# Down projection of a fused SSD and FFN block in three fp32r products, with low parts made by VectorE and a new order of the first body

## What was changed

The down weights and `inter` are split into a high and a low fp32r part. ScalarE copies `inter` to its high part (step `IH`, two slots behind `GU`), VectorE subtracts to get the low part (step `IL`, three slots behind), and `DN` becomes `down3`: for each of four token blocks, three products of 128 x 128 by 128 x 256. `inter` itself then has one buffer instead of two, and the high and low parts have two each. To make room, the ring of decay blocks in the last body has 5 slots in place of 6 (the fifth is `inter`), and some setup buffers share memory with later ones, with waits for it. The low parts of the down weights are made by VectorE in the `W down` step. The order of the fill steps in the first body is changed, with the slots of the logarithm, the scan and the decay. One copy (`pcoef_t`) goes from ScalarE to VectorE.

```diff
 FILL_ALONE = dict(enumerate([
-    ("T", 0), ("SP", 0), ("DT", 0), ("X", 0), ("X", 1), ("X", 2), ("W", "gate"), ("X", 3), ("W", "up"), ("GU", 0), ("X", 4),
-    ("C", 0), ("GU", 1), ("X", 5), ("C", 1), ("W", "down"), ("DN", 0), ("GU", 2), ("PAT", 0), ("DN", 1), ("GU", 3), ("C", 2),
-    ("Z", 0), ("DN", 2), ("GU", 4), ("C", 3), ("DN", 3), ("Z", 1), ("C", 4), ("GU", 5), ("C", 5), ("DN", 4), ("Z", 2),
+    ("T", 0), ("SP", 0), ("DT", 0), ("X", 0), ("X", 1), ("X", 2), ("W", "gate"), ("X", 3), ("W", "up"), ("X", 4), ("GU", 0),
+    ("C", 0), ("GU", 1), ("W", "down"), ("X", 5), ("Z", 0), ("DN", 0), ("C", 1), ("GU", 2), ("PAT", 0), ("DN", 1), ("GU", 3),
+    ("C", 2), ("DN", 2), ("GU", 4), ("C", 3), ("DN", 3), ("Z", 1), ("C", 4), ("GU", 5), ("C", 5), ("DN", 4), ("Z", 2),
     ("GU", 6), ("DN", 5), ("Z", 3), ("GU", 7), ("DN", 6), ("DN", 7)]))
 FILL = {True: FILL_SSD, False: FILL_ALONE}
 SLOTS = {b: max(f) + 1 for b, f in FILL.items()}
...
 DT_SLOT = {True: 1, False: 2}
-LOG_SLOT = {True: 9, False: 12}
-SCAN_SLOT = {True: 13, False: 17}
-DECAY_SLOT = {True: 15, False: 19}
+LOG_SLOT = {True: 9, False: 5}
+SCAN_SLOT = {True: 13, False: 9}
+DECAY_SLOT = {True: 15, False: 11}
 SPLIT_SLOT = 18
 STAT_SLOT = {True: 18, False: 24}
 NORM_SLOT = {True: 24, False: 30}
@@ -73,11 +73,11 @@
 PE_TAIL = [("YD", 30), ("GU", 6), ("YD", 31), ("DN", 5), ("DD", 0), ("Z", 0), ("GU", 7), ("CB", 0), ("BT", 0), ("OUT", 0),
            ("Z", 1), ("DN", 6), ("Z", 2), ("OUT", 1), ("ET", 0), ("OUT", 2), ("Z", 3), ("XT", 0), ("DN", 7), ("SS", 0),
            ("NT", 0), ("OUT", 3)]
-ACT_TAIL = [("GT", 6), ("DD", 0), ("ZT", 0), ("CT", 4), ("CT", 5), ("CT", 0), ("GT", 7), ("SQ", 0),
-            ("SQ", 1), ("CT", 1), ("BT", 0), ("ZT", 1), ("SQ", 2), ("ZT", 2),
+ACT_TAIL = [("GT", 6), ("DD", 0), ("ZT", 0), ("CT", 4), ("CT", 5), ("IH", 6), ("CT", 0), ("GT", 7), ("SQ", 0),
+            ("SQ", 1), ("CT", 1), ("IH", 7), ("BT", 0), ("ZT", 1), ("SQ", 2), ("ZT", 2),
             ("CT", 2), ("SQ", 3), ("CT", 3), ("ET", 0), ("ZT", 3), ("SS", 0), ("NT", 0)]
-DVE_TAIL = [("GM", 6), ("YS", 0), ("Y", 0), ("Z", 0), ("C", 4), ("C", 5), ("C", 0), ("Y", 1), ("GM", 7),
-            ("CB", 0), ("Y", 2), ("C", 1), ("Z", 1), ("Y", 3), ("Z", 2), ("C", 2),
+DVE_TAIL = [("GM", 6), ("YS", 0), ("Y", 0), ("Z", 0), ("C", 4), ("C", 5), ("IL", 6), ("C", 0), ("Y", 1), ("GM", 7),
+            ("CB", 0), ("Y", 2), ("C", 1), ("IL", 7), ("Z", 1), ("Y", 3), ("Z", 2), ("C", 2),
             ("C", 3), ("Z", 3), ("XT", 0), ("NT", 0), ("FIN", 0)]
 SSD_PART = ("YD", "YS", "Y", "SQ", "OUT", "SS", "FIN")
...
 def lm_slots(r):
-    return 6 if is_last(r) else 4
+    return 5 if is_last(r) else 4
 
...
         NIN = INTER + CB * P + R3
-        win_h, win_l = sb("win_h", [P, KT, NIN], F32R), sb("win_l", [P, KT, NIN], F32R)
+        NW = NIN - R3
+        win_h, win_l = sb("win_h", [P, KT, NW], F32R), sb("win_l", [P, KT, NW], F32R)
         wgu_h, wgu_l = sb("wgu_h", [P, KT, 2 * FFN], F32R), sb("wgu_l", [P, KT, 2 * FFN], F32R)
         wdt = sb("wdt", [P, KT, HEADS])
-        wdn = sb("wdn", [P, FB, HID])
+        wdn_h, wdn_l = sb("wdn_h", [P, FB, HID], F32R), sb("wdn_l", [P, FB, HID], F32R)
         wo = sb("wo", [P, XB, HID])
 
...
         res = sb("res", [P, NQ, HID])
-        inter = sb("inter", [P, 2, ST])
+        inter = sb("inter", [P, ST])
+        inter_h, inter_l = sb("inter_h", [P, 2, ST], F32R), sb("inter_l", [P, 2, ST], F32R)
         state = [sb(f"state{b}", [P, INTER]) for b in range(BATCH)]
 
...
             raw_in = sb("raw_in", [P, KT, NIN], c=early)
-            raw_out = sb("raw_out", [P, XB, HID], c=early)
+            raw_out = gz[:, 2:4, :].rearrange("p a (b h) -> p (a b) h", h=HID)
             shift = sb("shift", [P, 2, RPP], c=early)
...
+            wv = [sb(f"wv{i}", [P, RPP, SEG], c=early)[:] for i in range(2)]
+        wv.append(u[:, :, :].rearrange("p a b -> p (a b)")[:, 0:WROW].rearrange("p (j r) -> p j r", r=SEG))
         segl = sb("segl", [P, 4, 2, ST], BF16)
         upper = sb("upper", [P, 4 * P], BF16)
         ident_h = sb("ident_h", [P, P], BF16)
-        lm = sb("lm", [P, lm_slots(NST - 1), 4 * P])
+        lm = sb("lm", [P, XB, 4 * P])
...
                 w = slice(a0, a0 + 2)
-                return wdn[:, w, :], None, ps[:, :].rearrange("p (a h) -> p a h", a=2), 0.5
+                return wdn_h[:, w, :], wdn_l[:, w, :], ps[:, :].rearrange("p (a h) -> p a h", a=2), 0.5
             o = (kind == "up") * FFN
             c = slice(o + a0 * P, o + a0 * P + n)
...
             return psum[2] if is_last(r) and q % 2 else py
 
+        def lm_slot(r, k):
+
+            n = k % lm_slots(r)
+            return lm[:, n, :] if n < XB else inter[:]
+
         def times_cb(eng, r, k):
 
-            slot = lm[:, k % lm_slots(r), :].rearrange("p (h l) -> p h l", h=4)
+            slot = lm_slot(r, k).rearrange("p (h l) -> p h l", h=4)
             return eng.tensor_tensor(slot, slot, gm[:, k // G, :].unsqueeze(1).broadcast_to([P, 4, P]), ALU.mult)
 
...
                     nb = len(W_BANKS)
                     if n >= nb:
 
-                        whole = W_GROUPS[n - nb][0] == "down"
-                        pe.wait_ge(sm["w_high" if whole else "w_low"], n - nb + 1)
+                        pe.wait_ge(sm["w_low"], n - nb + 1)
                     for i, (a, b) in enumerate(parts):
                         c = b * FFN + a * P if kind == "down" else a * HID + b * P
...
                     last = nc.tensor.matmul(banks[t // 2][:, t % 2, :], a[:, t * P:(t + 1) * P], w,
                                             start=(first and t % 2 == 0), stop=final, skip_group_check=True)
                 last.then_inc(sm[used], 1)
+
+            def down3(j):
+
+                high, low = inter_h[:, j % 2, :], inter_l[:, j % 2, :]
+                for t in range(NQ):
+                    c = slice(t * P, (t + 1) * P)
+                    for n, (a, w) in enumerate(((high, wdn_h), (high, wdn_l), (low, wdn_h))):
+                        last = nc.tensor.matmul(pd[t // 2][:, t % 2, :], a[:, c], w[:, j, :],
+                                                start=(j == 0 and t % 2 == 0 and n == 0),
+                                                stop=(j == FB - 1 and n == 2), skip_group_check=True)
+                last.then_inc(sm["f_used"], 1)
 
             def seg(r, k):
...
 
                             pe.wait_ge(sm["evac_done"], s)
                         else:
-                            pe.wait_ge(sm["w_high"], len(W_GROUPS))
-                    pe.wait_ge(sm["pj_dve"], pj_count(s, B, "UP", j))
-                    down(inter[:, j % 2, :], wdn[:, j, :], pd, j == 0, j == FB - 1, "f_used")
+                            pe.wait_ge(sm["w_low"], len(W_GROUPS))
+                    pe.wait_ge(sm["inter_low"], FB * s + j + 1)
+                    down3(j)
                 elif kind == "OUT":
                     if j == 0:
...
 
-                act.wait_ge(sm["poly_t"], 1)
-                nc.scalar.activation(pcoef_t[:, :, :].rearrange("p a b -> p (a b)"), psum[W_BANKS[0]][:, 0:3 * P],
-                                     ACT.Copy).then_inc(sm["poly_t_ready"], 1)
                 for m, (i, n) in enumerate(SPLINE_ORDER):
                     if n == FIX:
...
                     pj_tanh(s, B, "GATE", j)
+                elif kind == "IH":
+                    act.wait_ge(sm["pj_dve"], pj_count(s, B, "UP", j))
+                    nc.scalar.activation(inter_h[:, j % 2, :], inter[:], ACT.Copy).then_inc(sm["inter_high"], 1)
                 elif kind in ("Z", "ZT"):
                     pj_tanh(s, B, "Z", j)
...
                     act.wait_ge(sm["m_used"], 32 * r + k - ring + 1)
-                slot = lm[:, k % ring, :]
+                if is_last(r) and k == XB:
+                    act.wait_ge(sm["f_used"], FB * NST)
+                slot = lm_slot(r, k)
                 if masked(r, k):
                     nc.scalar.activation(slot, seg_bank(r, k)[:], ACT.Exp, scale=-1.0).then_inc(sm["l_ready"], 1)
...
                         step(s, A, B, *FILL[B][k])
+                    if A and FILL[B].get(k - 2, NOTHING)[0] == "GU":
+                        step(s, A, B, "IH", FILL[B][k - 2][1])
                     if A and k == DT_SLOT[B] + 1:
 
...
 
+                dve.wait_ge(sm["poly_t"], 1)
+                V.tensor_copy(pcoef_t[:, :, :].rearrange("p a b -> p (a b)"),
+                              psum[W_BANKS[0]][:, 0:3 * P]).then_inc(sm["poly_t_ready"], 1)
                 dve.wait_ge(sm["ld_in"], 16)
-                link(V.tensor_copy(win_h[:], raw_in[:]))
-                V.tensor_tensor(win_l[:], raw_in[:], win_h[:].bitcast(F32), ALU.subtract).then_inc(sm["in_low"], 1)
+                link(V.tensor_copy(win_h[:], raw_in[:, :, 0:NW]))
+                V.tensor_tensor(win_l[:], raw_in[:, :, 0:NW], win_h[:].bitcast(F32), ALU.subtract).then_inc(sm["in_low"], 1)
 
             def spline():
...
                 for n, (k, parts) in enumerate(W_GROUPS):
```

(43 more changed lines are left out.)

## The program it belongs to

```python
xn = layernorm(x)                        # x: 2 x 2048 x 256, fp32, eps 1e-5
# FFN branch: the weights are splines of control points
gate_w, up_w = spline(gate_cp), spline(up_cp)       # 1024 x 256
down_w = spline(down_cp)                            # 256 x 1024
ffn = (silu(xn @ gate_w.T) * (xn @ up_w.T)) @ down_w.T
# SSD branch: 32 heads of 16, state 128, one group
gate, hBC, dt = split(xn @ in_proj_w.T)             # 512 + 768 + 32
hBC = silu(causal_conv4(hBC) + conv_b)
y = ssd_scan(hBC, softplus(dt + dt_bias), A) + D * xs
y = y * silu(gate)
ssd = (y * rsqrt(mean(y * y) + eps) * norm_w) @ out_proj_w.T
out = x + ssd + ffn
```

## Where the time went without the edit

| | before |
|---|---|
| median of 3 runs | 834.71 us (834.66 to 834.87) |
| profiled execution, its own time | 832.94 us |
| span in the profile | 831.2 us |
| mean granted TensorE clock | 0.987 |
| TensorE matmul busy | 776.5 us, 93% |
| TensorE weight load busy | 542.8 us, 65% |
| VectorE busy | 620.8 us, 75% |
| ScalarE busy | 528.8 us, 64% |
| GpSimd busy | 280.2 us, 34% |

### One profiled run, no edit

How to read it: one execution, slowest core, us unless ns; L and a number is a source line. 1 busy time by engine, 2 the same in 40 slices (tenths; PEclk the granted TensorE clock), 3 DMA queues, 4 the chain that set the end, 5 groups by cost and what they waited for, 6 DMA issues and landing times.

```text
span 831.2 us, 14575 instructions
## 1 busy us (share of the span) xinstructions
PE 776.5 (93%) x5335; PEld 542.8 (65%) x5405; DVE 620.8 (75%) x986; ACT 528.8 (64%) x1030; POOL 280.2 (34%) x324
## 2 busy tenths in 40 slices
PE   3869989999999999999999998999999999999988
PEld 1558855678666765668656785668656685667645
DVE  8463567877878867877878768887678777778686
ACT  4664288755877468755887458664787549764564
POOL 3123234403543143512444026421345035521332
PEclk9998999999999999999999999999999999999998
DMA  5722200040102120040200311030200401012100
GB/s 162 250 81 38 32 26 2 9 60 23 56 8 38 24 77 1 9 57 5 78 1 12 58 41 37 9 52 9 77 1 9 60 3 52 5 31 35 51 2 26
DMA packets 33527, 33.43 MB, mean 40 GB/s; under 512 B 11312, under 2 KB 28464, under 8 KB 33072
## 3 DMA queue, kind: packets, MB, share of 16 engines
q1 hardware_dynamic: 33456, 32.50, 17.2%
HBM read 23.81 MB, written 8.68 MB: 39 GB/s over the span
## 4 chain that ended last, share of the span: by engine, by line
PE 70%; ACT 13%; DVE 9%; issue 6%; another core or an unknown queue 1%; DMA 0%; DVEq 0%; ACTq 0%; SPq 0%
PE ps L646 29%; PE ps L668 17%; PE ps L718 7%; PE ps L694 4%; ACT lm L1127 3%; DVE lm L445 3%; PE ps L843 3%; PE ps L837 2%; ACT lm L1129 2%; DVE acc L1335 2%; PE ps L726 2%; ACT acc L1059 1%; DVE inter L1363 1%; ACT L1150 1%
## 5 line engine op out<-in xcount | busy, mean ns | idle before, releaser
L445 DVE TENSOR_TENSOR lm<-lm,gm 128x512 f32<-128x512 f32 x200 | 158.3, 795 | 70.8 <-ACT lm L1129 70.6
L1127 ACT ACTIVATE lm<-ps 128x512 f32<-128x512 f32 x240 | 142.1, 592 | 94.1 <-PE ps L694 63.7
L1129 ACT ACTIVATE lm<-lm 128x512 f32<-128x512 f32 x240 | 151.8, 632 | 7.5
L1335 DVE SCALAR_TENSOR_TENSOR acc<-pre,cw,acc 128x512 f32<-128x512 f32 x144 | 120.3, 837 | 10.9 <-ACT halo L1062 10.6
L668 PE MATMUL ps<-wdn,inter 128*128 128x256 f32 x512 | 123.4, 385 | 4.0 <-ACT wdn L992 3.7
L445 POOL TENSOR_TENSOR lm<-lm,gm 128x512 f32<-128x512 f32 x56 | 74.2, 1325 | 152.3 <-ACT lm L1129 135.4
L718 PE MATMUL ps<-lm,xpad 128*32 128x128 f32 x2048 | 107.0, 284 | 9.7 <-DVE lm L445 5.1
L646 PE MATMUL ps<-xnt_h,wgu_h 128*128 128x512 f32 x256 | 112.3, 439 | 3.2 <-DVE wgu_l L1283 3.1
L1011 ACT ACTIVATE th<-ps 128x512 f32<-128x512 f32 x96 | 56.8, 592 | 90.2 <-PE ps L646 87.5
L668 PEld LDWEIGHTS ps<-wdn,inter 128*128 128x128 f32 x512 | 96.8, 192 | 17.8 <-ACT wdn L992 3.9
L646 PE MATMUL ps<-xnt_l,wgu_h 128*128 128x512 f32 x256 | 102.4, 400 | 0.0
(11 more groups left out here) (194 smaller groups left out, 1275.4 us busy)
## 6 DMA issues: line engine op xcount, KB each, us to landing
e_sb<-e_rows SPq DMA_DIRECT2D x64, 128.0 KB, 5.3
xin<-in_hidden_states SPq DMA_DIRECT2D x16, 256.0 KB, 3.8
res<-in_hidden_states SPq DMA_DIRECT2D x16, 256.0 KB, 3.0
out<-res SPq DMA_DIRECT2D x16, 256.0 KB, 2.5
spline_w<-wv SPq DMA_DIRECT2D x3, 1032.0 KB, 6.1
segl<-a_parts SPq DMA_DIRECT2D x96, 8.0 KB
segr<-a_parts SPq DMA_DIRECT2D x96, 8.0 KB
raw_in<-in_in_proj_w SPq DMA_DIRECT2D x1, 1376.0 KB, 6.4
```

The source lines that it names most:

```text
L445: return eng.tensor_tensor(slot, slot, gm[:, k // G, :].unsqueeze(1).broadcast_to([P, 4, P]), ALU.mult)
L1127: nc.scalar.activation(slot, seg_bank(r, k)[:], ACT.Relu).then_inc(sm["seg_read"], 1)
L1129: nc.scalar.activation(slot, slot, ACT.Exp, scale=-1.0).then_inc(sm["l_ready"], 1)
L1335: ins = V.scalar_tensor_tensor(a, pre[:, j % 2, :, k:k + ST_B], cw[:, j, k:k + 1], a, ALU.mult, ALU.add)
```

## Expected

The prediction took TensorE to set the time: 834.7 us, minus 16 us saved on down steps, plus 5 us given back (4 us of waits, 1 us in the first and last bodies), near 823.5 us, range 813 to 834 us.

## Measured

The kernel now needs 1.5% less time.

The changed kernel takes 821.88 us (median of four runs, 819.98 to 823.38), against 834.68 us for the kernel before: ratio 0.9847, 95% interval 0.9821 to 0.9874. It is 1.5% faster. All times here are of undisturbed runs: of the ten runs with the full fp32 product put back, one took 1249.13 us at a granted clock of 0.56 and is left out.

What follows compares the result with a forecast made beforehand.

Steps and rivals of the forecast that it cites:

- What bounds the kernel: In a steady middle stretch: TensorE sets the time, busy 97.09 of 100 us, against VectorE 78.25 and ScalarE 68.06.
- The saving of one down step: On TensorE's 64 down steps: each saves 0.2 to 0.35 us, 13 to 21 us together, say 16 us.
- What comes back as waits: At inter's one buffer and the additions' places in the queues, the tails above all: 4 us of new waits.
- The first body: In the first body (low parts of the down weights, new order) and the last (shorter ring): 1 us given back.
- The rival: TensorE held for half of each of 64 subtractions: 26 us against 16 saved, 844 us; chance of slower 0.13.

## Looking back

### Why the prediction was right in its sum and wrong in two of its terms

The forecast was 823.5 us, from 834.7 minus 16 us on TensorE plus 5 us given back; 821.88 us was measured. The direction and the sum held, but two terms were mis-sized in opposite directions and largely cancelled. The kernel is faster for two causes: the three fp32r products are shorter than the full fp32 product (with that one put back and all else kept it took 834.85 us, 13.0 us more), and the new order of the first body fills a hole of TensorE (with the old order it took 829.56 us, 7.7 us more, 6.0 us of it ahead of the first full body). The subtractions for the low parts took 11.6 us away again: without them it took 810.29 us. By the two profiles, 5.9 us were gained ahead of the first full body and 4.4 us in the seven full bodies; the 2.6 us of the last stage go with its clock (0.99 and not 0.94), which differs from run to run.

**What bounds the kernel: right.** In the steady bodies TensorE was busy 97 of 100 us before and 96 after, so a shorter product in its queue pays, if nothing else holds the queue.

**The saving of one down step: right in kind, too small in the sum.** It was given as 0.2 to 0.35 us, with 0.25 us in the sum. The forecast's own terms, 1.82 us before less 1.4 to 1.55 us for twelve products, give 0.27 to 0.42 us, so it took the saving 0.07 us too low at both ends. By start times in the two traces, a step that stands between a decay product and a scan product went from 2.05 to 1.70 us (medians of 28 and 35 steps; five of the eight steps of a body). The other three lost 0.31, 0.35 and 0.13 us. A body's steps shed 5 x 0.35 + 0.79 = 2.54 us where the forecast had 8 x 0.25 = 2.0 us; for 64 steps that makes some 20 us (an estimate) and not 16. Weight loads were no obstacle: behind the first, the products of a step start 0.11 to 0.12 us apart.

**What comes back as waits: the step that failed.** The forecast gave 4 us for the whole kernel, since VectorE at 85 of 100 us would still have idle time for 64 subtractions of 0.8 us (0.68 us in the trace). On average that is so, but a steady body went only from 95.95 to 95.35 us: of 2.54 us saved, 1.94 us came back. For the 54 steps of the seven full bodies that makes some 17 us saved (an estimate) and 4.4 us kept, so near 13 us came back. The forecast looked for the new waits in the tails above all; a steady body's tail got 0.86 us shorter, of which its three down steps are 0.79, and the loss lay elsewhere.

The main cause, 1.56 us of a body's 1.94, is shown by runs. In the last quarter of each body VectorE has the first normalization of the next tokens in its queue ahead of the sum into y, which TensorE needs for its next scan product. VectorE reaches that normalization 0.6 us later relative to a GpSimd product of lm than before (0.02 us after that product's start instead of 0.59 us ahead of it).

The subtraction does not push it there by its length alone: between the two VectorE still waits 0.69 us for ScalarE's next block of lm (0.80 us before). With the subtraction left out and ScalarE's copy kept, the normalization starts 0.25 us ahead of the product, so 0.34 of the 0.61 us stand without the subtraction. Their likely source is ScalarE's copy: it stands right ahead of the lm blocks for which VectorE waits, and VectorE's product of lm starts 0.49 us later against TensorE's scan products than before. A kernel with the subtraction and without the copy was not tried, so this part is not shown.

Beside GpSimd's product the normalization took 1.41 us and not 0.40 us, y came late, and TensorE stood idle for 1.49 us: between two scan products 2.40 us became 3.61 us, although the down step in between had lost 0.35 us. The seventh full body has no normalization, as no tokens follow; it went from 96.0 to 94.0 us and gained 2.0 us where the five before it gained 0.6 each. The first one, with six down steps in its window and not eight, even lost 0.6 us. Four runs bear on the cause:
- with the normalizations one slot later the kernel took 813.56 us and not 821.88, TensorE's waits on y fell from 10.8 to 2.7 us, and that stretch between two scan products fell from 3.61 to 2.29 us, which is 1.32 of the 1.56 us;
- with that GpSimd product cut from 512 columns to 4 and every queue in its order, the normalization took 0.41 us, the wait 0.47 us, the same stretch 2.60 us, and the kernel 817.45 us. So 1.01 us of the 1.32 is the meeting itself, the rest the place in the queue;
- with no subtraction at all it took 810.29 us, and its seven bodies 647.6 us, only 0.8 us less than with the normalizations moved;
- with the full fp32 product put back and copies and subtractions kept, the normalization took 1.41 us again: it is the added work on VectorE and ScalarE that brings the two together, not TensorE's speed.

The Trainium skill, page "SBUF — State Buffer", section "Who interferes with whom", says that a `tensor_scalar` of VectorE in a 2-port mode and a GpSimd instruction need the same pair of ports, and that whichever starts first holds it for its whole length while the other stands still. This trace agrees: GpSimd's product began at 441.96 us and ended at 443.23, the normalization began at 441.98 and ended at 443.39, and cutting the product gave back 1.00 us.

The rest of what came back in a steady body is small: 0.39 us in a wait on res ahead of the first down step, 0.35 us more ahead of the third quarter's first scan product, and shifts between waits on inter and lm that come out 0.4 us in favour of the changed kernel. They stood the same in the runs without the subtraction and with the normalizations moved. With the full fp32 product put back the second was gone and the first was there with 0.35 us, so the second comes with the faster step and the first with the copy or inter's single buffer; which of these was not tried.

**The first body: wrong in sign.** The forecast counted the new order, the low parts of the down weights and the last body's shorter ring of lm buffers together as a cost of 1 us. The order of the fill steps alone is worth several microseconds: taken back out of the changed kernel, the time was 829.56 us and not 821.88; put alone into the kernel before, 829.58 us and not 834.26 (the median of before beside that run). Between the two orders the stretch ahead of the first full body differs by 6.0 us in the changed kernel and by 6.1 us in the kernel before. Before, TensorE waited 3.7 us for the down weights, and with their low parts the old order makes it 6.9 us, with the granted clock at 0.50 behind it (1.2 GHz). The new order puts two projections there. The 3.7 us stood in the profile before, as TensorE's longest idle time ahead of a down product; the forecast did not put it beside the new order of the steps.

**The rival: right in kind.** The strongest case against was that TensorE would be held for half of each subtraction, 26 us in all, and end at 844 us. The subtractions did hold it, by 11.6 us (821.88 against 810.29 without them), or 0.18 us each; not by their sum, but mostly by one meeting in each of six bodies. With the full fp32 product put back and all additions kept the kernel took 834.85 us, the same as the kernel before beside it (834.10 us, ratio 1.0006 with an interval of 0.9987 to 1.0025): the additions use up what the new order gains, and the fp32r products earn 13.0 us on top.

### What to carry to other kernels

When work is added to an engine with idle time, its average load tells little. Find the operation behind the added one that the bounding engine waits for, list what stands between the two in the queue, and look at what the other engines start at the moment to which it all shifts; here moving one operation that nobody needs soon behind one that is needed now gave 8.3 us, more than half of what the whole change gave. And when a diff reorders a list of steps, put the longest waits of that stretch beside the new order before calling it neutral.

### What the hardware showed that was not expected

- A VectorE `TENSOR_SCALAR` of 128 x 256 took 0.40 to 0.41 us alone and 1.41 us when it began 0.02 us after a GpSimd `TENSOR_TENSOR` of 128 x 512; with the GpSimd instruction cut to 4 columns it took 0.41 us at the same distance.
- A VectorE `TENSOR_TENSOR` of 128 x 512 that adds a result of TensorE into `y` took 0.68 us though it began 0.02 us after such a GpSimd product.
- VectorE's convolution tap (a `SCALAR_TENSOR_TENSOR` of 128 x 512) took 0.74 us alone and 1.55 us when it began 0.5 us after a GpSimd product of 1.50 us. It ended 0.56 us behind that product. It did so in the kernel before too, so it is part of neither time's difference.
- A hole of 6.9 us on TensorE was followed by a granted clock of 0.50 (1.2 GHz), at which the 256-column fp32r products started 0.21 us apart; without the hole they started 0.12 us apart. In the kernel before, a hole of 3.7 us was followed by 0.51 over the next 6.1 us.
